# Attention and gated feed-forward on one core: start order, one more buffer of softmax weights, low part last in a pass, last output in four banks

### What does this kernel compute?

```python
def xattn(q, k, v, mask):            # k = v = context, (b, 64, 8, 16)
    scores = einsum('bsgrd,btgd->bgrst', q, k) / sqrt(16) + mask
    return einsum('bgrst,btgd->bsgrd', softmax(scores), v)

def ffn(x):                          # weights are scaled per 128x128 block
    g = x @ (w1 * w1_scale).T
    u = x @ (w3 * w3_scale).T
    return (silu(g) * u) @ (w2 * w2_scale).T

x = x + xattn(layernorm(x), ctx, ctx, mask)
x = x + ffn(layernorm(x))
```

### What was edited?

- GpSimd takes the first power of the layer norm (`root_of(0)`) ahead of the subtraction that makes the mask's low part; `root_of(1)` follows it.
- The exponentials `e` get four buffers (`EXPS`), and the fourth quarter of the first sequence no longer waits for a values product. The scaled mask and the array of maxima no longer share memory.
- All four masks of the second half of the token scores are multiplied together after the first half's token scores; for the second half's scores VectorE writes two of the four masks; the transposes of the maxima (`half_rows`) are taken out of `half_scores`, and the second one stands ahead of `half_shift(0)`.
- The turned-back activations of the first sequence's second norm go to `s_ps` and no longer to the banks of `g` and `u`. In each pass's first product the low-part products of `xn_lo` come last, with the wait for them; VectorE takes one statistic ahead of the two low halves.
- Spreading the maximum and subtracting are two calls; where `at+2` is the middle slot of a step, the subtraction moves one slot later, behind `hidden`.
- The last pass's output goes to four banks of `s_ps`; the last two output steps are taken quarter by quarter, and each quarter is added and stored by itself.

```diff
+EXPS = 4
...
+SPREAD = {at + 2: q for q, at in OCTET_AT.items()}
+SUBTRACT = {at + 2 + ((at + 2) % 3 == 1): q for q, at in OCTET_AT.items()}
...
-            return FOURS[j][:, :, i * S:(i + 1) * S], e[:, (2 * j + i) % 3, :, :]
+            return FOURS[j][:, :, i * S:(i + 1) * S], e[:, 2 * j + i, :, :]
...
-                return f_ps[:, 2 + j, :]
+                return f_ps[:, 2 + j, :] if turned or which == 0 else s_ps[:, 2 + j, :]
...
+        def y_bank(b, o):
+            return s_ps[:, o, 0:S] if b == B - 1 else y_ps[:, o // 2, o % 2 * S:(o % 2 + 1) * S]
...
+            for o in range(OCTS):
+                sp.wait_ge(y_taken, 2 * (B - 1) + o + 1)
+                sp.dma_start(out[...one quarter...], xs[:, o, (B - 1) * S:B * S]).then_inc(out_done, 16)
...
+            def half_rows(j):
+                if j == 0:
+                    pe.wait_ge(top_max, 1)
+                    half_masks(0, 0)
+                    half_masks(0, 1)
+                pe.wait_ge(top_max, 2 + j)
+                pe.transpose(FOURS[j][:, 3, 0:P], tops[...], ident[:, :]).then_inc(top_turned, 1)
...
+                half_masks(j, 2)
+                pe.wait_ge(rows_done, j + 1)
+                half_masks(j, 3)
+                if j == 1:
+                    pe.wait_ge(masks_half, 1)
...
             def hidden_half(n, kind):
-                if kind == 0 and n % CHUNKS == 0:
+                first = kind == 0 and n % CHUNKS == 0
+                if first:
                     pe.wait_ge(xn_hi_done, 2 * (b + 1))
-                    pe.wait_ge(xn_lo_done, 2 * (b + 1))
...
-                    last = pe.matmul(dst, w_hi[:, ring, kind, o, :], xn_lo[:, b % 2, o, :], ...)
+                    if not first:
+                        last = pe.matmul(dst, w_hi[:, ring, kind, o, :], xn_lo[:, b % 2, o, :], ...)
+                if first:
+                    pe.wait_ge(xn_lo_done, 2 * (b + 1))
+                    for o in range(OCTS):
+                        last = pe.matmul(dst, w_hi[:, ring, kind, o, :], xn_lo[:, b % 2, o, :], ...)
...
+            def last_outputs():
+                output_weights(STEPS - 2)
+                for o in range(OCTS):
+                    output_part(STEPS - 2, o)
+                    if o == 0:
+                        output_weights(STEPS - 1)
+                    output_part(STEPS - 1, o).then_inc(y_done, 1)
...
-            token_masks(1, [f_ps[:, r, :] for r in range(2)])
...
-            token_masks(1, [f_ps[:, r, :] for r in range(2, 4)])
+            token_masks(1, [f_ps[:, r, :] for r in range(4)])
             token_scores(1)
+            half_rows(0)
             half_scores(0)
+            half_rows(1)
             half_shift(0)
...
-                if slot - 2 in SCORE:
-                    subtract(SCORE[slot - 2])
+                if slot in SPREAD:
+                    spread(SPREAD[slot])
+                if slot in SUBTRACT:
+                    subtract(SUBTRACT[slot])
...
+            dve.tensor_scalar(f_ps[:, 0:2, :], mask_sums[:, TILE:2 * TILE], 1.0, None, ALU.mult)   # views left out
+              .then_inc(masks_half, 1)
...
+            statistics(1, 0, 0)
             low_half(0, 0)
             low_half(0, 1)
-            statistics(1, 0, 0)
...
-                if (j, i) == (1, 1):
-                    act.wait_ge(v_done, 1)
...
+            root_of(0)
+            pool.wait_ge(ln_root, 1)
             pool.wait_ge(const_act, 1)
             pool.tensor_tensor(mask_split[T:P, :], mask_raw[T:P, :], mask_split[T:P, :].bitcast(F32), ALU.subtract)
             pool.wait_ge(mask_done, 1)
-            for k in range(2):
-                root_of(k)
+            root_of(1)
```

More of the change, by code:

```diff
@@ L100 @@
 SCORE = {at: q for q, at in OCTET_AT.items()}
+SPREAD = SUBTRACT = {at + 2: q for q, at in OCTET_AT.items()}
+MASKED = [q for q in OCTET_AT if q >= 2 * OCTS and q % OCTS]
+SCORE = {at: q for q, at in OCTET_AT.items()}
+SPREAD = {at + 2: q for q, at in OCTET_AT.items()}
+SUBTRACT = {at + 2 + ((at + 2) % 3 == 1): q for q, at in OCTET_AT.items()}
 WEIGHT = {at + 4: q for q, at in OCTET_AT.items()}
@@ L148, in build @@
         maxs = sb("maxs", [P, 32])
-        tops = sb("tops", [P, 2, 4, 4, 8])
-        mask_sums = tops[:, :, :, :, :].rearrange("p j r k z -> p (j r k z)")
-        e = sb("e", [P, 3, 4, S])
+        att = sb("att", [P, ATTS, S])
+        tops = att[:, 3, :].rearrange("p (j r k z) -> p j r k z", j=2, r=4, k=4)
+        mask_sums = sb("mask_sums", [P, S])
+        e = sb("e", [P, EXPS, 4, S])
         mask_raw = e[:, 1, 0, :]
@@ L160, in build @@
         rows = sb("rows", [P, S])
-        att = sb("att", [P, ATTS, S])
         scl = sb("scl", [P, CHUNKS, 3, OCTS])
@@ L197, in build @@
         sums_done = sem("sums_done")
+        masks_half = sem("masks_half")
         mask_done = sem("mask_done")
@@ L329, in _ @@
                     store((k - CHUNKS) // LATER)
-            store(B - 1)
-            sp.wait_ge(out_done, 16 * 2 * B)
+            for o in range(OCTS):
+                sp.wait_ge(y_taken, 2 * (B - 1) + o + 1)
+                sp.dma_start(out[(B - 1) // 2, :, o, (B - 1) % 2 * S:(B - 1) % 2 * S + S], xs[:, o, (B - 1) * S:B * S]).then_inc(out_done, 16)
+            sp.wait_ge(out_done, 16 * (2 * (B - 1) + OCTS))
         @block.tensor
@@ L385, in half_masks @@
                           skip_group_check=True)
+            def half_rows(j):
[4 more added lines that the diff above has]
+                pe.wait_ge(top_max, 2 + j)
+                pe.transpose(FOURS[j][:, 3, 0:P], tops[:, j, :, :, :].rearrange("p r k z -> p (r k z)"), ident[:, :]).then_inc(top_turned, 1)
             def half_scores(j):
@@ L445, in sum_turn_input @@
                 for o in range(OCTS):
-                    last = pe.matmul(t_bank(0, 1, j)[:, o * P:(o + 1) * P], xs[:, o, tokens(0, j)], ident[:, :],
+                    last = pe.matmul(t_bank(0, 1, j, True)[:, o * P:(o + 1) * P], xs[:, o, tokens(0, j)], ident[:, :],
                                      start=(o == 0), stop=False, skip_group_check=True)
@@ L452, in sum_turn_attention @@
                 for o in range(OCTS):
-                    last = pe.matmul(t_bank(0, 1, j)[:, o * P:(o + 1) * P], att[:, o, j * TILE:(j + 1) * TILE], ident[:, :],
+                    last = pe.matmul(t_bank(0, 1, j, True)[:, o * P:(o + 1) * P], att[:, o, j * TILE:(j + 1) * TILE], ident[:, :],
                                      start=False, stop=(o == OCTS - 1), skip_group_check=True)
@@ L483, in values @@
                     pe.matmul(dst[32 * r:32 * r + 32, S:2 * S], ones_p[:, :, :].rearrange("p w d -> p (w d)"),
-                              e[:, q % 3, r, :], start=True, stop=True)
+                              e[:, q % EXPS, r, :], start=True, stop=True)
                 for r in range(4):
-                    last = pe.matmul(dst[32 * r:32 * r + 32, 0:S], vp[:, b, o, :], e[:, q % 3, r, :], start=True, stop=True)
+                    last = pe.matmul(dst[32 * r:32 * r + 32, 0:S], vp[:, b, o, :], e[:, q % EXPS, r, :], start=True, stop=True)
                 last.then_inc(v_done, 1)
@@ L516, in hidden_half, with output_weights @@
                     pe.matmul(dst, w_lo[:, ring, kind, o, :], xn_hi[:, b % 2, o, :], start=False, stop=False)
-                    last = pe.matmul(dst, w_hi[:, ring, kind, o, :], xn_lo[:, b % 2, o, :], start=False, stop=(o == OCTS - 1))
-                last.then_inc([g_done, u_done][kind], 1)
[L520 to L524, removed]
+                    if not first:
+                        last = pe.matmul(dst, w_hi[:, ring, kind, o, :], xn_lo[:, b % 2, o, :], start=False, stop=(o == OCTS - 1))
+                if first:
+                    pe.wait_ge(xn_lo_done, 2 * (b + 1))
+                    for o in range(OCTS):
+                        last = pe.matmul(dst, w_hi[:, ring, kind, o, :], xn_lo[:, b % 2, o, :], start=False, stop=(o == OCTS - 1))
+                last.then_inc([g_done, u_done][kind], 1)
+            def output_weights(n):
+                k = LOAD_OF[n]
                 if k >= AHEAD:
@@ L529, in output_step, with output_part @@
                 pe.wait_ge(h_lo_done, n + 1)
+            def output_part(n, o):
+                b, ring = n // CHUNKS, LOADS[LOAD_OF[n]][1]
                 hi, lo = h_hi[:, n % H_BUFS, :], h_lo[:, n % H_BUFS, :]
-                for o in range(OCTS):
[L532 to L537, removed]
+                y = y_bank(b, o)
+                fresh = n % CHUNKS == 0 and (o % 2 == 0 or b == B - 1)
+                pe.matmul(y, w_hi[:, ring, 2, o, :], hi, start=fresh, stop=False, skip_group_check=True)
+                pe.matmul(y, w_hi[:, ring, 2, o, :], lo, start=False, stop=False, skip_group_check=True)
+                return pe.matmul(y, w_lo[:, ring, 2, o, :], hi, start=False, stop=(n % CHUNKS == CHUNKS - 1), skip_group_check=True)
+            def output_step(n):
+                b = n // CHUNKS
+                if n % CHUNKS == 0 and 0 < b < B - 1:
```

(42 more changed lines are left out.)

### What did one profiled run look like?

One profiled execution on the slowest core, in us unless ns is written; L12 is line 12 of the kernel. 1 busy time (PEld: TensorE's weight loads), 2 busy tenths in 40 slices (PEclk: granted clock), 3 DMA queues, 4 the chain that ended last, 5 costly groups with the idle time before them and its releaser, 6 DMA issues.

```text
span 326.1 us, 7455 instructions
## 1 busy us (share of the span) xinstructions
PE 312.1 (96%) x2807; PEld 285.9 (88%) x2807; DVE 196.9 (60%) x397; ACT 191.5 (59%) x533; POOL 183.2 (56%) x226
## 2 busy tenths in 40 slices
PE   7899888999999799999999999999999999999995
PEld 3577777988889798998999998998999999999995
DVE  3648768876969456767866556867865232332232
ACT  2585798888796225658664415657665215666630
POOL 3576897596967611455548611455558413556640
PEclk9999999999999999999999999999999999999999
DMA  5827264657442301122131301122132202233002
GB/s 135 277 37 227 65 168 111 176 159 193 142 139 73 123 2 64 34 88 65 45 97 41 123 2 64 34 77 60 63 96 80 83 2 98 73 89 96 2 0 66
DMA packets 30674, 29.14 MB, mean 89 GB/s; under 512 B 12976, under 2 KB 19504, under 8 KB 30640
## 3 DMA queue, kind: packets, MB, share of 16 engines
q1 hardware_dynamic: 29552, 28.54, 30.0%
q10 hardware_dynamic: 1088, 0.13, 0.3%
HBM read 26.56 MB, written 2.10 MB: 88 GB/s over the span
## 4 chain that ended last, share of the span: by engine, by line
PE 76%; DVE 12%; ACT 6%; issue 3%; DMA 1%; POOL 1%; SPq 1%; DVEq 0%; POOLq 0%; ACTq 0%
PE f_ps L515 14%; PE f_ps L516 13%; PE f_ps L517 13%; PE f_ps L534 7%; PE f_ps L535 7%; PE f_ps L536 7%; ACT w_raw L836 3%; PE s_ps L471 2%; PE s_ps L483 2%; DVE max L664 2%; DVE e L676 2%; PE s_ps L486 1%; PE s_ps L350 1%; PE s_ps L359 1%; DMA e<-mask_dram 1%
## 5 line engine op out<-in xcount | busy, mean ns | idle before, releaser
L515 PE MATMUL f_ps<-xn_hi,w_hi 128*128 128x256 f32 x448 | 128.8, 287 | 4.2 <-issue 2.6
L516 PE MATMUL f_ps<-xn_hi,w_lo 128*128 128x256 f32 x448 | 126.5, 282 | 0.0
L517 PE MATMUL f_ps<-xn_lo,w_hi 128*128 128x256 f32 x448 | 126.5, 282 | 0.0
L966 POOL TENSOR_TENSOR w_lo<-w_raw,w_hi 128x512 fp32r<-128x512 f32 x78 | 100.3, 1292 | 35.6 <-DVE w_hi L717 35.5
L836 ACT ACTIVATE w_raw<-w_raw,scl 128x128 f32<-128x128 f32 x344 | 107.2, 390 | 1.4 <-DMA w_raw<-w_dram 1.4
L515 PEld LDWEIGHTS f_ps<-xn_hi,w_hi 128*128 128x128 f32 x448 | 84.8, 189 | 11.5 <-issue 10.5
L516 PEld LDWEIGHTS f_ps<-xn_hi,w_lo 128*128 128x128 f32 x448 | 84.3, 188 | 0.0
L517 PEld LDWEIGHTS f_ps<-xn_lo,w_hi 128*128 128x128 f32 x448 | 84.1, 188 | 0.0
L998 POOL TENSOR_TENSOR h_lo<-h,h_hi 128x256 fp32r<-128x256 f32 x56 | 41.3, 737 | 66.6 <-ACT h_hi L873 64.3
L694 DVE SCALAR_TENSOR_TENSOR tg<-th,f_ps 128x256 f32<-128x256 f32 x56 | 23.5, 419 | 73.9 <-ACT th L864 73.9
L534 PE MATMUL f_ps<-h_hi,w_hi 128*128 128x256 f32 x224 | 64.2, 287 | 0.0
(11 more groups left out here) (129 smaller groups left out, 313.4 us busy)
## 6 DMA issues: line engine op xcount, KB each, us to landing
w_raw<-w_dram SPq DMA_DIRECT2D x87, 256.0 KB, 2.7
xs<-xr_dram SPq DMA_DIRECT2D x8, 256.0 KB, 4.1
out_dram<-xs SPq DMA_DIRECT2D x8, 256.0 KB, 2.2
kt<-kd_dram SPq DMA_DIRECT2D x28, 32.0 KB, 2.6
vp<-vd_dram SPq DMA_DIRECT2D x16, 16.0 KB, 2.5
e<-sel_dram SPq DMA_DIRECT2D x2, 64.0 KB, 2.7
kt<-kd_dram ACTq DMA_DIRECT2D x4, 32.0 KB, 3.1
e<-mask_dram SPq DMA_DIRECT2D x1, 128.0 KB, 3.9
```

Of the source, the lines that this page charges most:

```text
L515: pe.matmul(dst, w_hi[:, ring, kind, o, :], xn_hi[:, b % 2, o, :], start=(o == 0), stop=False)
L516: pe.matmul(dst, w_lo[:, ring, kind, o, :], xn_hi[:, b % 2, o, :], start=False, stop=False)
L517: last = pe.matmul(dst, w_hi[:, ring, kind, o, :], xn_lo[:, b % 2, o, :], start=False, stop=(o == OCTS - 1))
L966: pool.tensor_tensor(w_lo[:, slot, kind, :, :], w_raw[:, kind, k % RAW, :, :], w_hi[:, slot, kind, :, :].bitcast(F32), ALU.subtract).then_ ...
```

### How fast was the old version?

| what | before |
|---|---|
| median of 3 runs | 328.09 us (327.92 to 328.26) |
| the profiled execution, its own time | 328.14 us |
| its span in the profile | 326.1 us |
| TensorE busy | 312.1 us, 96% |
| VectorE, ScalarE, GpSimd busy | 196.9, 191.5, 183.2 us |
| TensorE busy in 23 to 37 us | 12.15 of 14.00 us |
| TensorE busy in 37 to 50 us | 12.00 of 13.00 us |
| TensorE busy in 140 to 320 us | 179.42 of 180.00 us |
| granted TensorE clock | 1.00 in every stretch |

### What was predicted before the run?

TensorE was taken to bound the loop from 140 us on. Gains of 1.35 + 0.8 + 0.9 + 0.3 = 3.35 us, cut to 3.1, gave 325.0 us, 8 in 10 between 323.9 and 326.5.

### Did it help?

New time over old: 0.9977, so close to no change.

| what | before | after |
|---|---|---|
| median of 10 runs | 327.94 us (327.77 to 328.49) | 327.34 us (326.31 to 328.15) |
| ratio, 95% interval | | 0.9977 (0.9969 to 0.9985) |
| the profiled execution, its own time | 328.14 us | 327.36 us |
| its span | 326.1 us | 324.5 us |
| span in the runs of the change with a mean clock of 0.994 to 0.995 (7 of 10) | | 324.9 to 325.7 us |

The change is faster by 0.60 us (0.23%), where 3.1 us were predicted, and 327.34 us lies outside the predicted range. The spread is new: the runs of before lie within 0.7 us of each other, those of the change within 1.8 us. The mean clock in the table is the mean granted TensorE clock of a whole run. By their times alone the ten runs of the change do not fall into two kinds, because two of the three with the undisturbed clock have about 1 us more outside their span than the others; by their spans they do.

The account below looks back on a forecast made before the run.

Parts of the forecast that it names:

- The start: Ahead of the loop: earlier norm (0.9 us) and low part last (0.5 us) start the loop at about 34.15, gaining 1.35 us.
- The first pass: Two stalls of 1.4 us waiting for `h` end by deferring the subtraction; values may wait for the exponent; 0.8 us gained.
- The second pass: The 1.73 us ahead of its first product, taken as waiting for the low part, hides eight products: 0.9 us gained.
- The end: Last add falls from 0.67 to about 0.42 us, smaller store; last step may wait 0.2 us; net 0.3 us gained.
- The 0.25 us that were held back in the forecast for ScalarE's weight work: First pass: earlier TensorE meets ScalarE's weight work and some gain is taken back, so 3.35 us became 3.1.

### Why was the prediction wrong?

The change makes the kernel only 0.60 us faster (327.94 to 327.34 us; 3.1 us were forecast). There are two causes. First, TensorE's lead (how much earlier it reaches a point than in the kernel before) ends in an idle stretch at 104 to 107 us, which lasts until GpSimd has made the low part of the next weights: 1.94 us of lead go in, 1.18 come out. Second, that stretch grew from 1.73 to 2.48 us, and in two runs of three TensorE's granted clock then fell to half for a few us, which made the span about 1.0 us longer. With ten useless matmuls put into the stretch and nothing else changed the kernel took 326.27 us, with a mean clock of 0.999 to 1.000 in all five runs. The change alone took 326.97 us beside it and 327.34 in the first ten runs, and had a mean clock of 0.994 or 0.995 in 10 of all 15.

Step by step:

- The start was to bring the loop forward by 1.35 us, to 34.15: the norm 0.9 us earlier, because GpSimd's second power would follow the first at once, and 0.5 us from putting the products with the low half last. It brought 1.42, to 34.11. The first power stayed near its place (29.40 to 29.15) and the low half left the path, as told. But ahead of the second power GpSimd still waited 0.54 us for VectorE, and the power came only 0.65 us earlier, and the products with the low half last gave 0.77 us. The two errors cancel, and the closeness of the sum is luck.
- The first pass was to gain 0.8 us: moving the subtraction behind `h` ends 1.4 us of waits for `h`, and the exponent might be awaited instead. The waits came out so: 1.4 us of `h` gone, 0.6 us of exponent new. The lead grew less, by 0.52 us (1.42 to 1.94): by 0.1 over the wait of 1.0 us at 51 us, by 0.4 over that of 0.4 us at 90 us. And this gain ends at the next point, while the moved subtraction puts the exponent, ScalarE's weight work, the statistics and GpSimd's queue 0.33 us later. With the subtraction alone put back ahead of `h` the last step of the first pass began at 106.61 us instead of 106.91, and the kernel took 326.45 us. So the term had the wrong sign.
- The second pass was to gain 0.9 us, since the 1.73 us ahead of its first product were taken for the wait for the norm's low half, which eight products could now overtake. This is the step that failed, and it brought nothing: the lead is 1.18 us behind that gap and 1.23 at the end of the last add. The product behind the gap is not the second pass's first but the first of step 13, the last of the first pass, and it waited for GpSimd's low part of its weights: subtraction and product are 0.10 us apart before and 0.09 us after. VectorE's low half of the norm ended only by coincidence 0.2 us ahead of the product in the kernel before; in the changed one it ended 0.96 us ahead. With the norm's powers moved behind the weights on GpSimd the gap shrank to 0.22 us, and 1.3 us came back as a wait for that norm; the kernel took 325.87 us.
- The end was to bring 0.3 us: a last add shorter by 0.25, a smaller store, and perhaps 0.2 us of waiting. It brought 0.4 in the span. The last add takes 0.42 instead of 0.67 us, but the interleaved last step waits 0.24 us for its low part, so the lead at the end of the last add is still 1.23 us; the rest is the quarter's store, behind which the span ends after 2.3 us instead of 2.67.
- The clock stood in no term. It was 1.00 in every stretch of the trace before, so I took it as given. The sum as it came: 1.42 us at the start, -0.24 by the gap (1.42 of lead, 1.18 left, the 0.52 made on the way included), 0.4 at the end, 1.6 us in all, less 1.0 us in most runs for the clock. The 0.25 us that were held back in the forecast for ScalarE's weight work were too little, and GpSimd was the engine to look at.

That most runs lose 1.0 us to the clock is read from 15 runs: ten with a mean clock of 0.994 or 0.995 have spans of 324.9 to 325.8 us, five with 0.999 or 1.000 have 324.5 or 324.6. The trace of one of the ten shows the drop itself, from about 108.3 to 111.7 us, with products 0.21 instead of 0.12 us apart; the nine others have no trace, and that it lies at the same place in them is taken from their mean clocks. The Trainium skill, page "TensorE: Matmul & The Clock Gate", section "HAM oscillation — how this bites in real kernels", tells that an idle wait between groups of matmuls makes the gate put the engine back to half rate and that the next group then starts cold. The trace agrees that a fall to half rate follows the idle wait. It differs in that the group behind the wait started at the full clock (1.00 from 106.90 to 108.3 us) and fell only then, and in 5 of 15 runs not at all.

Open: two of the five runs with an undisturbed clock took 327.36 and 327.43 us with spans of 324.5 and 324.6, 2.8 us beyond the span where the other three have 1.8. That further 1 us lies outside what the trace holds. The kernels that store the last output by quarters have 1.8 to 1.9 us outside their span in 35 of 40 runs and 2.6 to 2.9 in five; the kernels with the store of before have 1.9 to 2.1 in all of 40. So the quarter stores seem to give 0.2 us more outside the span, and the odd 1 us comes only with them; no run tests them alone, and the cause stays open.

### What carries over to other kernels?

Before a gap of the bottleneck engine is put into a sum, find the instruction that ends it by name and step, and compare its start with the end of every candidate, the helpers' queues above all: two engines ended within 0.2 us of this product, and the wrong one was picked. Here the next trace already told them apart (0.09 against 0.96 us). A lead counts only if the slowest chain into the next meeting point has it too; a reordering that frees the bottleneck engine but delays a helper by 0.3 us can lose, as the moved subtraction did. And a lead that only lengthens an idle stretch of TensorE can cost more than it brings, through the clock. So look at the mean clock of every run and not at one trace, and try to fill or shorten such a stretch.

### What did the runs show of the hardware?

- An idle stretch of TensorE of 2.45 to 2.48 us (read in two traces) was followed by the half clock in 10 of 15 runs. With a stretch of 1.71 to 1.73 us the mean clock was 0.998 to 1.000 in 30 runs of the kernel before and 1.00 in four without the moved subtraction; a fifth of these had 0.658 and 424.67 us, a much larger loss of a cause that no run shows. With the stretch filled with useless products it was 0.999 to 1.000 in all of 16 runs. The drop came not in the gap but about 1.4 us after TensorE was busy again (106.90 to 108.3 us), and lasted some 3.4 us under nearly full load.
- A drop of 3.4 us at half speed moved everything behind it by 1.28 us in that trace, 0.95 us by the medians of the spans (325.45 against 324.5). Both are less than half of 3.4. A product followed the other after 0.21 us against 0.12, so it took less than twice as long (0.09 of 0.21 for 3.4 us is 1.46 us), and TensorE stood for 0.17 us of that stretch anyway, where it stood for 0.26 us at the full clock.
- A 128x128 product in full float32 on the unit matrix cost 0.22 us (20 in 4.47 us).
